# Row maxima of two heads by one VectorE instruction, with four PSUM banks for maxima and three for scores

### What is the reference?

```python
def attention(q, k, v, mask=None):            # 16 heads of 16 columns
    logits = einsum('bqhd,bkhd->bhqk', q, k)  # scaled
    if mask is not None:
        logits = logits + mask
    p = softmax(logits, axis=-1)
    return einsum('bhqk,bkhd->bqhd', p, v)

def reference(x, ctx, mask, ...):             # x (8, 512, 256), ctx (8, 1601, 256)
    xn, cn = rmsnorm(x, gq), rmsnorm(ctx, gkv)
    x = xn + attention(xn @ wq.T, cn @ wk.T, cn @ wv.T) @ wo.T + bo   # "L0": 512 queries, 1601 keys
    h = layernorm(x)
    x = x + attention(q(h), k(h), v(h), mask) @ ow.T + ob             # "self": 512 x 512, masked
    h = layernorm(x)
    x = x + attention(cq(h), ck(ctx), cv(ctx)) @ cow.T + cob          # "cross": 512 x 1601
    h = layernorm(x)
    return x + gelu(h @ fc1.T + b1) @ fc2.T + b2
```

### What does the change do?

The two long attentions take their maxima for two heads at a time: two matmuls, of an even and an odd head, write two neighbouring banks of the max ring, and one `tensor_reduce` over both banks (128 x 2 x 401) writes two columns of `part_max`. The order and the number of these matmuls stay. The max ring grows from three banks to four, the score ring shrinks from four to three, and all small jobs now take score banks. In the masked self attention the maxima stay as they were, on the larger ring; `junk`, their unused result, has one slot for each max bank, and the constant `ones_b` is cut to 128 columns and copied by a DMA with another source pattern.

```diff
@@ -47,8 +47,8 @@
 MAX_ROWS = PH * HT
 HB = 512 // HQ
 TB = PH // HB
-SB = 4
-MB = 3
+SB = 3
+MB = 4
 NP = 2
 NCP = 7
 NTP = 2
@@ -108,6 +109,15 @@
         self.count += 1
         one = Use(self.first + i, reader, self.full[i].next(), self.read[reader][i].next(), self.last[i])
         self.last[i] = one.read
+        return one
+
+    def use_two(self, reader):
+
+        i = self.count % len(self.full)
+        self.count += 2
+        one = Use(self.first + i, reader, self.full[i].next(2), self.read[reader][i].next(), None)
+        one.befores = [x for x in self.last[i:i + 2] if x]
+        self.last[i] = self.last[i + 1] = one.read
         return one
 
 
@@ -133,6 +143,7 @@
 
     def __init__(self, of, qt, j, chunk):
         self.of, self.qt, self.j, self.chunk = of, qt, j, chunk
+        self.two = not of.st.masked
         row = j * HT + qt if of.st.masked else (j % NPAR * PB + j // NPAR) * HT + qt
         self.col = row * of.st.NCH + chunk
 
@@ -158,7 +169,7 @@
     def __init__(self, n):
         self.n, self.unit, self.part = n, UNITS[n // NPASS], n % NPASS
         self.st, self.half = self.unit.st, self.unit.half
-        order = [(qt, c, j) for qt in range(HT) for c in range(self.st.NCH) for j in range(PH)]
+        order = [(qt, c, j) for qt in range(HT) for c in range(self.st.NCH) for j in range(0, PH, 1 if self.st.masked else NPAR)]
         if n == 0:
             order.sort(key=lambda x: x[1] // 2)
         self.maxima = [MaxItem(self, qt, j, c) for qt, c, j in order]
@@ -444,7 +455,7 @@
         ident = sb("ident", [P, P])
         ident_b = sb("ident_b", [P, P], BF16)
         ident_h = sb("ident_h", [P, P], F16)
-        ones_b = sb("ones_b", [P, S], BF16)
+        ones_b = sb("ones_b", [P, P], BF16)
         all_ones = sb("all_ones", [P, P])
         one_col = sb("one_col", [P, DC])
         bound_vec = sb("bound_vec", [P, 3, DC])
@@ -547,7 +558,7 @@
                 slot.masked = {c: masked.next() for c in DVE_MASKED if one.st.masked}
                 slot.pooled = {c: (pool_masked.next(), late_exp.next()) for c in POOL_MASKED if one.st.masked}
             for item in slot.maxima:
-                item.use = m_ring.use("dve")
+                item.use = m_ring.use_two("dve") if item.two else m_ring.use("dve")
             if slot.prev:
                 one, i = slot.prev
                 pv_at[one.n, i] = pv_done.next()
@@ -557,8 +568,7 @@
             if slot.max_end:
                 ready_at[slot.max_end.n] = max_ready.next()
             for job in slot.jobs():
-                free_ring = m_ring if slot.step and not slot.maxima else s_ring
-                job.use = (free_ring if job in slot.fills else small_ring).use(job.reader)
+                job.use = s_ring.use(job.reader)
                 name = (job.kind, job.st, job.half)
                 jobs.setdefault(name, []).append(job)
                 if job.split:
@@ -746,8 +756,9 @@
                     if which == "self_ones":
                         for i in range(NXP):
                             sp.wait_ge(*ring_last["x", i][0])
-                        src = ones_b[PR:PR + NPART, :].unsqueeze(1).broadcast_to([NPART, H, S])
-                        sp.dma_start(keys_self[PR:PR + NPART, :, :], src).then_inc(self_ones, 16)
+                        n = H * S // P
+                        src = ones_b[PR:PR + NPART, :].unsqueeze(1).broadcast_to([NPART, n, P])
+                        sp.dma_start(self_flat[PR:PR + NPART, :].rearrange("p (n t) -> p n t", n=n), src).then_inc(self_ones, 16)
                     else:
                         sp.wait_ge(*jobs["value", CROSS, None][-1].use.full)
                         for e in range(NPAR):
@@ -1154,7 +1165,9 @@
                             m = mask_q[:, half * HT + item.qt, c0:c0 + cw]
                             op = nc.vector.tensor_tensor_reduce(junk[:, use.bank - SB, 0:cw], bank(use)[:, 0:cw], m, 1.0, LOWEST, ALU.add, ALU.max, dst)
                         else:
-                            op = nc.vector.tensor_reduce(dst, bank(use)[:, 0:cw], AX.X, ALU.max)
+                            step = PB * HT * st.NCH
+                            dst = part_max[:, item.of.n % 2, item.col:item.col + step + 1:step]
+                            op = nc.vector.tensor_reduce(dst, psum[:, use.bank:use.bank + NPAR, 0:cw], AX.X, ALU.max)
                         op.then_inc(use.read[0], 1)
                         if steps:
                             split_maxima(*steps.pop(0))
@@ -1578,14 +1591,16 @@
                                 loaded.add((st, unit.g, k0))
                                 pe.wait_ge(*key_at[st, unit.g, k0])
                         use = item.use
+                        if item.two:
+                            for one in use.befores:
+                                pe.wait_ge(*one)
+                            for e in range(NPAR):
+                                nc.tensor.matmul(psum[:, use.bank + e, 0:cw], queries_h[e * PW:e * PW + KP, unit.slot, j // NPAR, qt * P:(qt + 1) * P],
+                                                 keys(st)[e * PW:e * PW + KP, unit.g * GH // NPAR + j // NPAR, c0:c0 + cw], start=True, stop=True,
+                                                 tile_position=(e * PW, 0)).then_inc(use.full[0], 1)
+                            continue
                         if use.before:
                             pe.wait_ge(*use.before)
-                        if st is not SELF:
-                            b, e = divmod(j, NPAR)
-                            nc.tensor.matmul(bank(use)[:, 0:cw], queries_h[e * PW:e * PW + KP, unit.slot, b, qt * P:(qt + 1) * P],
-                                             keys(st)[e * PW:e * PW + KP, unit.g * GH // NPAR + b, c0:c0 + cw], start=True, stop=True,
-                                             tile_position=(e * PW, 0)).then_inc(use.full[0], 1)
-                            continue
                         nc.tensor.matmul(bank(use)[:, 0:cw], queries[0:PR, unit.slot, j, qt * P:(qt + 1) * P],
                                          keys(st)[0:PR, unit.g * GH + j, c0:c0 + cw], start=True, stop=True).then_inc(use.full[0], 1)
```

### What did one profiled run look like?

One profiled execution on the slowest core, in us unless ns is written; L12 is line 12 of the kernel. 1 busy time (PEld: TensorE's weight loads), 2 busy tenths in 40 slices (PEclk: granted clock), 3 DMA queues, 4 the chain that ended last, 5 costly groups with the idle time before them and its releaser, 6 DMA issues. The chain is left out here.

```text
span 580.2 us, 11339 instructions; the slowest of 8 cores (570.2 to 580.2 us)
## 1 busy us (share of the span) xinstructions
PE 513.8 (89%) x4124; PEld 235.1 (41%) x4124; DVE 397.0 (68%) x959; ACT 368.7 (64%) x653; POOL 108.8 (19%) x126
## 2 busy tenths in 40 slices
PE   2788999999999999985787878799899999989898
PEld 2553334343333434462333444133333333334377
DVE  2547778989889833244989885986599988982030
ACT  2541078978879869640466758135599978977922
POOL 6200020100690010052454446000000000010010
PEclk9997589999889989997889998657699989999999
DMA  7057653306100003427012313140010000000000
GB/s 206 20 131 101 92 156 56 58 1 190 72 1 2 1 16 104 109 54 110 26 36 48 58 30 77 12 147 0 11 38 2 2 2 3 1 2 1 2 19 18
DMA packets 29962, 29.23 MB, mean 50 GB/s; under 512 B 5056, under 2 KB 26545, under 8 KB 29905
## 3 DMA queue, kind: packets, MB, share of 16 engines
q1 hardware_dynamic: 29621, 28.52, 21.9%
q10 hardware_dynamic: 288, 0.00, 0.0%
HBM read 21.71 MB, written 6.42 MB: 48 GB/s over the span
## 5 line engine op out<-in xcount | busy, mean ns | idle before, releaser
L1357 ACT ACTIVATE probs<-psum,score_scale 128x512 f32<-128x512 f32 (+1 forms) x416 | 252.5, 695 | 64.9 <-PE psum L1539 63.4
L1157 DVE TENSOR_REDUCE part_max<-psum 128x1 f32<-128x401 f32 (+1 forms) x512 | 257.1, 564 | 40.2 <-PE psum L1585 39.5
L1616 PE MATMUL psum<-probs,values_ctx 128*17 128x256 f32 (+1 forms) x1664 | 138.7, 409 | 4.1 <-ACT o_sum L1391 3.0
L1585 PE MATMUL psum<-keys_cross,queries 48*128 48x401 f16 (+1 forms) x256 | 81.8, 380 | 5.5 <-DVE part_max L1157 4.3
L1585 PE MATMUL psum<-keys_l,queries 48*128 48x401 f16 (+1 forms) x256 | 78.2, 371 | 5.5 <-DVE part_max L1157 3.2
L1539 PE MATMUL psum<-queries,keys_cross 50*128 50x256 f16 (+1 forms) x416 | 54.6, 292 | 4.6 <-ACT probs L1357 3.3
L1539 PE MATMUL psum<-queries,keys_l 50*128 50x256 f16 (+1 forms) x416 | 52.7, 285 | 0.7 <-ACT probs L1357 0.3
L1585 PEld LDWEIGHTS psum<-keys_cross,queries 48*128 48x128 f16 x256 | 22.6, 97 | 68.0 <-DVE part_max L1157 44.7
L1616 PEld LDWEIGHTS psum<-probs,values_ctx 128*17 128x17 f32 (+1 forms) x1664 | 28.6, 96 | 52.9 <-issue 46.0
L1155 DVE CUSTOM_DVE_ANT_0 junk<-psum,masks 128x512 bf16<-128x512 f32 x64 | 41.5, 681 | 10.5 <-PE psum L1589 10.2
L1585 PEld LDWEIGHTS psum<-keys_l,queries 48*128 48x128 f16 x256 | 22.1, 96 | 65.0 <-DVE part_max L1157 45.7
(11 more groups left out here) (153 smaller groups left out, 567.9 us busy)
## 6 DMA issues: line engine op xcount, KB each, us to landing
keys_cross<-k_parts_cross SPq DMA_DIRECT2D x12, 200.1 KB, 4.8
masks<-in_L_xattn_fc_w SPq DMA_DIRECT2D x2, 1024.0 KB, 6.6
keys_cross<-in_ctx_T SPq DMA_DIRECT2D x2, 800.5 KB, 7.7
probs<-in_ctx SPq DMA_DIRECT2D x3, 512.0 KB, 8.3
queries<-q_parts_self SPq DMA_DIRECT2D x24, 64.0 KB, 2.4
keys_self<-k_parts_self SPq DMA_DIRECT2D x12, 128.0 KB, 5.3
k_parts_L<-mask_parts SPq DMA_DIRECT2D x6, 200.5 KB, 5.0
k_parts_cross<-keys_self SPq DMA_DIRECT2D x6, 200.5 KB, 3.0
```

The source lines that it names most:

```text
L1157: op = nc.vector.tensor_reduce(dst, bank(use)[:, 0:cw], AX.X, ALU.max)
L1357: nc.scalar.activation(weights_of(c), bank(use)[0:r], ACT.Exp, scale=score_scale[0:r, SC[one.st]:SC[one.st] + 1]).then_inc(use.read[0], 1)
L1585: nc.tensor.matmul(bank(use)[:, 0:cw], queries_h[e * PW:e * PW + KP, unit.slot, b, qt * P:(qt + 1) * P], keys(st)[e * PW:e * PW + KP, unit ...
L1616: last = nc.tensor.matmul(o_ps[32 * j:32 * j + VH, part * HQ:(part + 1) * HQ], values(st)[0:r, unit.g, t, one.head(j), :], probs[0:r, of.n ...
```

### What were the times without the change?

| | us |
|---|---|
| median of 3 runs | 581.91 (580.32 to 584.61) |
| profiled execution, its own time | 581.98 |
| its span on the slowest core | 580.2 |
| TensorE busy (matmul) | 513.8 (89%) |
| VectorE busy | 397.0 (68%) |
| ScalarE busy | 368.7 (64%) |
| 512 reductions of maxima (VectorE) | 257.1, mean 564 ns |
| 416 exponentials of the long attentions (ScalarE) | 252.5, mean 695 ns |

### What happened to the run time?

New time over old: 1.079, so slower.

| | before | after |
|---|---|---|
| median | 582.51 us (4 runs) | 630.07 us (4 runs) |
| profiled execution, its span on the slowest core | 580.2 us | 623.7 us |
| median of the 8 cores' spans in it | 574.4 us | 619.4 us |
| the reductions of maxima (512 before, 256 after), VectorE busy | 257.1 us | 242.8 us |
| TensorE busy | 513.8 us | 497.8 us |

The ratio is 1.079, with a 95% interval of 1.068 to 1.090: slower by 8%. Where a kernel has no ratio it is compared by the median span of its eight cores and by the length of passes.

The account below looks back on a forecast made before the run. The prediction took VectorE's reductions to set the long attentions' pace, ScalarE's exponentials just behind. From 582 us it took 9 us of gain and added 3 us for fewer score banks and projections: 576 us, range 564 to 591 us.

Parts of the forecast that it names:

- VectorE's reductions set the pace: Long attentions, 450 to 500 us: VectorE busy 45.42 us, ScalarE's exponentials just behind at 43.93 us.
- The bound of 3%: Long attentions: pace can fall from VectorE's to ScalarE's, at most the 3% between 45.4 and 43.9 us.
- One costs 0.49 us, some 0.08 us of that is fixed: Long attentions: removing 256 of 512 reductions frees about 256 x 0.08 = 20 us of VectorE, near 7%.
- That gives 6 to 12 us: Long attentions, over some 270 us: time gained from the pace falling to ScalarE's and slightly less slack.
- I charge 2 us: Long attentions: with three score banks, one 0.61 us exponential must cover 0.45 us of scores and the signals; cost 2 us.
- the strongest way to the other side: Long attentions: ScalarE lacks scores 0.1 us or more at most of 208 tiles, adding some 20 us; slower by over 1%: 0.26.
- 1 to 2 us: Masked self attention: fewer score banks may cost 1 to 2 us; its masked maxima keep their form.
- And projections the rest: Projections: they may cost what remains of the 3 us total loss, after the score-bank charges; no separate size given.
- The case feared most, 592 us: Long attentions: scores missing at most key tiles add some 20 us against 9 won; slower by over 1%: 0.26.

### Why was the prediction wrong?

The kernel became slower by 8% (582.5 to 630.1 us), where 576 us was forecast and 564 to 591 us was the range. Two costs make it, and neither is the reduction itself: one score bank less, with a program that waits for two free banks before a tile's scores, and the projections that were moved into the score banks. By the median span of the eight cores, step by step: moving the bank alone took the kernel from 574.4 to 603.3 us (+28.9); the pairing on top, 598.1 us, changed nothing that stands clear of the scatter of 6 us; the projections in score banks made 619.4 us of it (+21.3). An undisturbed pass below is a pass of a long attention with hardly any small jobs in it, at full clock.

- **"VectorE's reductions set the pace" of the long attentions.** Right. With each reduction cut to half its columns an undisturbed pass fell from 16.6 to 15.7 us and the time by 4.1%. The bound of 3% that the prediction took from two busy times was too low: the pass fell by 5%.
- **"One costs 0.49 us, some 0.08 us of that is fixed", so one reduction over two banks frees 20 us of VectorE in all.** Somewhat large. Three over two banks took 2.78 us with the last 0.98 us long, so 0.90 us from start to start, against 0.48 us for one bank by the same reckoning: 0.06 us saved for each pair, and VectorE's busy time for them fell by 14.3 us, from 257.1 to 242.8 us. (The fixed part itself was sized well: 200 columns took 0.28 us from start to start and 401 took 0.48 us, which leaves 0.08 us.)
- **"That gives 6 to 12 us" of the time.** This step failed. With three score banks filled two at a time an undisturbed pass took 17.8 us with the pairing and without it: the wait for banks set the pace, and the time that VectorE saved was saved for nobody. With that wait removed, the pairing cost 9.0 us of span (578.0 to 587.0 us) and 1.0 us of an undisturbed pass (16.4 to 17.4 us). TensorE waited for the three small VectorE steps that hand over a pass's maxima, since a reduction of 0.98 us instead of 0.56 us stood between each two; put together, the steps took 0.43 instead of 1.98 us and a pass 17.0 instead of 17.4 us. The other 0.6 us stay open.
- **"I charge 2 us" for the third score bank in the long attentions.** This is the step that failed worst. The prediction had the mechanism, with three banks a tile's scores wait until the first exponential of the tile before is read, and named 0.1 us a tile and 20 us as the strongest way to the other side. The measured loss was (17.8 - 16.6)/13 = 0.09 us a tile, some 19 us over 208 tiles. The sum left no room for it: from the end of the first exponential it takes 0.14 us to the scores, 0.39 us for them and 0.02 to 0.10 us to the next exponential, and only 0.49 us of the second exponential is left by then, not the whole 0.61 us that the prediction set against it. It had to be the likeliest case. With the scores sent bank by bank, each after a wait for its own bank, and the same three banks, passes took 16.4 us and 25.3 of the 28.9 us came back: the cause is the wait for both banks ahead of all four matmuls.
- **"1 to 2 us" for the self attention.** Too small: it went from 100.6 to 107.4 us, and took 104.2 to 108.2 us in the other kernels with three score banks.
- **"And projections the rest" of those few us.** Missed outright. They cost 21.3 us; put in score banks alone, with four of them and nothing else changed, 18.6 us (ratio 1.037). The diff showed it in one line: the eight key projections of steps without maxima had max banks that nobody else used then. A key projection's bank is given free by VectorE a step later, and the idle time that this puts ahead of score matmuls went from 0.2 us to 13.0 us; the stretch from the eighth pass to the self attention, where these projections are, went from 64.9 to 85.0 us.
- **TensorE's clock** had no term. A core spent 135 us (median) at the lower of its two levels, 1.2 GHz, against 96 us before, and by the price seen among the cores of the kernel before (0.37 us of span for each us) that is, as an estimate, some 14 of the 45 us. It is a part of the costs above and not one beside them, as the spans of every kernel hold it.

The case feared most, 592 us, had the one mechanism right and still fell short of the measured time by 38 us: the projections, the self attention and a gain that never came were not in it.

The Trainium skill, "Perfetto Trace Analysis", section "Optimization Strategy", says that the same gap repeated for a stretch on the engine that should be saturated can mean that PSUM has no room for the next tile. The trace agrees: 126 of 206 tiles began 0.10 to 0.22 us after the exponential that frees their bank. But the room was enough once each bank was waited for by itself, with 130 tiles early again. The Trainium skill, "Perfetto Trace Analysis", section "Optimizing Scalar/DVE Operations", says that smaller instructions may finish work sooner where VectorE is not saturated but makes others wait. The trace agrees as far as it goes: VectorE, busy for 43.6 us of 50 in full passes, made TensorE wait before the transposition of the maxima, and with reductions of 0.98 us in the way the three steps ahead of it took 0.84 us longer.

### What carries over to other kernels?

Before a ring loses a buffer, write the loop of one step in signals: if what must happen between a buffer's release and its next use (here 0.14 + 0.39 + 0.02 to 0.10 us) is longer than the work left on the reader (0.49 us), the loss comes at every step, not now and then. Look whether a wait for several buffers can be split, which here was worth nearly a whole bank. Read one-line changes of where small jobs live as closely as the headline change: here the length of time for which a job held its buffer mattered, not its size. And when instructions are merged, look for short steps placed between them that another engine waits for.

### What did the runs show that was not expected?

- Three score banks, with a wait for each bank by itself, are as good as four in a full pass: 16.4 against 16.6 us.
- In the first passes of L0 the changed kernel spread the cores: the fourth pass took 17.8 to 18.4 us where the clock was full and 20.2 us where the granted clock was 0.79 to 0.84, while before, and with the three score banks alone, it was full there on every core (16.6 or 16.7 us, and 17.7 or 17.8 us). With the steps of the maxima together it was full again, and the pass took 17.0 us on all cores.
- The changed kernel kept TensorE less busy (497.8 against 513.8 us), yet its cores' mean granted clock was lower, 0.885 to 0.903 against 0.903 to 0.925. It added to the time wherever it fell: the fifth pass of cross attention took 18.8 us at 1.00, 20.1 us at 0.92 and 21.1 us at 0.84, on three groups of cores in the same execution.
